# A linear-attention block one pipeline step shorter: values one step behind the exponents, two weight buffers instead of three

## The chip, the cores and the metric

The kernel runs on one core of a Trainium2 chip. The metric is the time of one execution on the device in microseconds.

## The reference

A decoder of four layers works on x of 8 batch rows x 256 tokens x 256 features. Each layer adds an attention, a cross-attention and a feed-forward part, each to a layer-normalised x. Only the first attention of layer 0 matters here:

```
x = x + L0_attn(layernorm(x), in_proj, conv_w, dt_bias, A_log, L, D, norm_w, out_proj)
```

It is a log-linear attention in the manner of a state-space layer, with 32 heads of 64 features, 128 states and 15 levels of a Fenwick partition. A projection gives a gate z (2048 features), the inner input X with B and C (2304 features, passed through a causal convolution of four taps and silu), and for each head a step size and the level scales. For each head, the token-by-token weights are the product of C and B, the exponential of a sum of decays, and the level's scale; the output is those weights times X, plus D times X, gated with silu(z), root-mean-square normalised over 2048 features and projected back to 256.

## The kernel before

All work is float32. Function `layer0_attn` writes one long program for each engine; semaphores tie the programs together, and each engine keeps strictly to its written order. The loop runs over steps s. A step handles one pair of heads of one batch row: 8 rows x 16 pairs = 128 pairs (`PAIRS`). `a` (or `at`) is the position s % 16 in the batch row. While row rho-1 goes through its 16 pairs, the projections, the convolution and the decays of row rho are made in the same steps; the table `A_AT` says which of these items stand in which position. The sixteen steps before s = 0 make the first row's inputs.

TensorE does in step s, in this order: `exponents(s)` (L2498, L2501: the exponents of a pair, into the two banks of the ring `rs`), `values(s - 2)` (L2516, L2518, L2522: weights times X, both heads, into the one bank `y_bank`), in even steps `picks(s + 2)` (L2487: the decays of two pairs into the ring `rv`), and then the items of `items_at(s)`:

- X: projection of a chunk of the input (L2415), 9 per batch row
- D: decays (L2423); QK: products of C and B (L2437); TU, TN: transposes of the scan's results (L2444); XT: transposes of the convolved input (L2431)
- Z: gate products (L2454), two items in positions 3, 7, 11, 15
- O: output product of four pairs (L2463), at the end of positions 2, 6, 10, 14
- SS: the squares summed over partitions (L2472), at the end of position 3

These items share three banks in turn, in the order of the list `order`: an item waits until the one three before it has been emptied, by ScalarE or VectorE.

ScalarE does `exps(s)` (L2554, L2555: exp into a buffer of `ex`), then bias passes and first taps of X (L2576, L2589), at position 4 exp and ln of the step sizes (L2647, L2650), the square of two finished pairs (L2624) in even steps, silu (L2596) and gates (L2612), and at position 4 a Sqrt (L2667). A change of function may need a table load.

VectorE does `masked_rows(s + 2)` (L2724, into `ru`), `gated(s - 2)` (L2743: y bank times gate, into `yzT`), `attend(s)` (L2733: ex times the C-B products), in even steps `values(s // 2)` (L2704, into `xs`), then by position: magnitude, softplus (L2753), products (L2781 to L2785), scan (L2759 to L2773), direct (L2792), levels, offset, biases, the convolution (L2715), `output` (L2817), `mean_square` and `finish` (L2829 to L2834). GpSimd only adds squares (L2679).

Waits around the change: `values(g)` on TensorE waits for `attend(g)`, `xs` and, as there is one y bank, for gated(g-1):

```python
if g:
    pe.wait_ge(sig("yz"), g)
...
pe.wait_ge(sig("att"), g + 1)
pe.wait_ge(sig("xs"), g // 2 + 1)
```

Of the kernel before, what the change touches and what calls it, by code (L numbers as in the profile page):

```python
# [18 lines left out]
P = 128  # L19
B, T, D = 8, 256, 256  # L20
# [12 lines left out]
ACT = mybir.ActivationFunctionType  # L33
# [2215 lines left out]
def layer0_attn(c):  # L2249
# [17 lines left out]
    NPX, NPH = MX // 2, H // 2  # L2267
    PAIRS = B * NPH
    GRP = 4
    NZ, NY = 8, 6  # L2270

# [4 lines left out]
    SILU_AT = {3: (0, 1), 7: (2,), 11: (3, 4, 5), 15: (6, 7, 8)}  # L2276
    FIRST, LAST = -NPH, PAIRS + 6

    def items_at(s):

        rho, a = s // NPH + 1, s % NPH
        keys = [("XT", rho - 1, p) for p in (6, 7, 8)] if a == 0 and 1 <= rho <= B else []
        if rho < B:
            keys += [(what, rho, n) for what, n in A_AT.get(a, [])]
        if a == 3 and rho >= 2:
            keys.append(("SS", rho - 2, 0))
        if a % GRP == 2 and 0 <= s - 6 and s - 6 < PAIRS:
            keys.append(("O", (s - 6) // GRP, 0))
        if a % GRP == 3 and 0 <= s + 1 < PAIRS:
            keys += [("Z", s + 1, 0), ("Z", s + 3, 0)]  # L2290
        return keys
# [7 lines left out]
    with ExitStack() as stack:  # L2299
        sb = c.tiles(stack, "L0a")  # L2300
# [26 lines left out]
        nb, coef = ([sb(f"{n}{i}", [P, TB, H]) for i in range(2)] for n in ("nb", "coef"))  # L2327
# [3 lines left out]
        ru = [sb(f"ru{i}", [P, 2, T]) for i in range(2)]  # L2331
        ex = [sb(f"ex{i}", [P, 2, 3 * P]) for i in range(3)]
        xs = [sb(f"xs{i}", [P, TB, T]) for i in range(2)]
# [29 lines left out]
        with nc.Block() as block:  # L2363
# [33 lines left out]
            def _(pe):  # L2397
# [105 lines left out]
                def values(g):  # L2503
# [8 lines left out]
                    pe.wait_ge(sig("xs"), g // 2 + 1)  # L2512
                    e = ex[g % 3]
                    of = lambda j, t: x[:, t, (2 * i + j) * HD:(2 * i + j + 1) * HD]
# [11 lines left out]
                for s in steps:  # L2526
                    if 0 <= s < PAIRS:
                        exponents(s)
                    if 2 <= s <= PAIRS + 1:
                        values(s - 2)  # L2530
                    if s % 2 == 0 and 0 <= s + 2 < PAIRS:
                        picks(s + 2)
                    for what, rho, n in items_at(s):
                        if what in ("TU", "TN"):
                            turn_rows(what, rho, n)
                        else:
                            {"X": project, "D": decays, "XT": turn, "QK": inner, "Z": gate, "O": output, "SS": squares}[what](rho, n)

            @block.scalar
            def _(act):  # L2540
# [5 lines left out]
                def exps(g):  # L2546
                    r, i = divmod(g, NPH)
                    if i == 0:
                        act.wait_ge(sig("nb"), r + 1)
                    if g >= 3:  # L2550
                        act.wait_ge(sig("valued"), g - 2)
                    for j in range(2):
                        bank, h = rs.take(act), 2 * i + j
                        a(ex[g % 3][:, j, 0:T], bank[:, 0:T], ACT.Exp, bias=nb[r % 2][:, 0, h:h + 1])  # L2554
                        rs.empty(a(ex[g % 3][:, j, T:3 * P], bank[:, T:3 * P], ACT.Exp, bias=nb[r % 2][:, 1, h:h + 1]))  # L2555

# [69 lines left out]
                for s in steps:  # L2626
# [6 lines left out]
                    if rho < B:  # L2633
# [18 lines left out]
                        if at == 6:  # L2652
                            act.wait_ge(sig("floored"), rho + 1)
                            a(sp[:, 0], sp[:, 0], ACT.Ln).then_inc(sig("logs"), 1)
                            a(sp[:, 1], sp[:, 1], ACT.Ln).then_inc(sig("logs"), 1)
                    if s % 2 == 0 and 0 <= s - 4 < PAIRS:
                        square(s - 4)
                    if at in SILU_AT:
# [3 lines left out]
                        if 0 <= s + 1 < PAIRS:  # L2662
                            gates(s + 1)
                            gates(s + 3)
                    if at == 4 and rho >= 2:
                        act.wait_ge(sig("mean_sq"), rho - 1)
                        a(ss[:, :, 2], ss[:, :, 1], ACT.Sqrt).then_inc(sig("rms"), 1)  # L2667

            @block.gpsimd
            def _(pool):  # L2670
# [10 lines left out]
                for s in steps:  # L2681
                    if s % 2 == 0 and 0 <= s - 4 < PAIRS:
                        add_squares(s - 4)

            @block.vector
            def _(dve):
# [43 lines left out]
                def attend(g):  # L2730

                    dve.wait_ge(rs.emptied, 2 * (g + 1))
                    vec.tensor_tensor(ex[g % 3][:], ex[g % 3][:], qk[g // NPH % 2][:].unsqueeze(1).to_broadcast([P, 2, 3 * P]),  # L2733
                                      ALU.mult).then_inc(sig("att"), 1)
# [101 lines left out]
                for s in steps:  # L2836
                    rho, at = s // NPH + 1, s % NPH
                    if 0 <= s + 2 < PAIRS:
                        masked_rows(s + 2)
                    if 2 <= s <= PAIRS + 1:  # L2840
                        gated(s - 2)
                    if 0 <= s < PAIRS:
                        attend(s)
                    if s % 2 == 0 and 0 <= s < PAIRS:
                        values(s // 2)
                    if rho < B:
# [16 lines left out]
                        if at in CONV_AT:  # L2863
                            convolve(rho, CONV_AT[at])
                    if at % GRP == 2 and 0 <= s - 6 < PAIRS:
                        output((s - 6) // GRP)
                    if at == 3 and rho >= 2:
                        mean_square(rho - 2)
                    if at == 5 and rho >= 2:
                        finish(rho - 2)  # L2870
# [167 lines left out]
```

## Time and profile before

| what | us |
|---|---|
| median of 3 runs | 4094.19 |
| lowest, highest | 4092.01, 4094.95 |
| the profiled execution, its own time | 4094.19 |
| its span, first to last instruction | 4092.4 |
| TensorE matmul busy | 3091.0 (76%) |
| VectorE busy | 2400.1 (59%) |
| ScalarE busy | 1718.0 (42%) |
| mean granted TensorE clock | 0.875 of full |
| the steps of `layer0_attn` in the span, about | 97 to 1061 |

The profile gives for each engine when an instruction began and how long it took, and puts idle time down to the engine that released it. PE is TensorE, PEld its weight loads, DVE VectorE, ACT ScalarE, POOL GpSimd. L2516 is line 2516 of the kernel. The chain that ended last covers only the last stage of this long kernel, so the stages must be read from the timeline.

### The profile page before, as it was taken

The page shows a single profiled execution, that of the slowest core. Times are in us where ns is not written, and L with a number is a line of the kernel's source. Part 1 is how long each engine was busy: PE and PEld are TensorE (multiplying, and loading weights), DVE is VectorE, ACT ScalarE, POOL GpSimd, SP SyncE. Part 2 cuts the span into 40 slices and gives each one's busy share as a digit, 9 for nine tenths or more (in the row PEclk, how much of TensorE's full clock was granted, in tenths as well). Part 3 has the DMA queues.
Part 4 walks back from the last instruction along what each step waited for, and adds up shares of the span by engine and source line. Part 5 has one row for each costly group of instructions (what it writes and reads, how often), then busy time and mean ns, then how long its engine had stood idle before and what let it go on. Part 6 is the DMA issues. An engine that isn't in the chain of part 4 may idle for free. (4 is left out here: it accounts for less than half of the span.)

```text
span 4092.4 us, 55297 instructions
## 1 busy us (share of the span) xinstructions
PE 3091.0 (76%) x18773; PEld 2227.0 (54%) x18773; DVE 2400.1 (59%) x5103; ACT 1718.0 (42%) x4137; POOL 733.5 (18%) x855
## 2 busy tenths in 40 slices
PE   5999999999677982776777571696596438998787
PEld 4777777777565671444444331444495325555575
DVE  6766676665466326566666779797214665555423
ACT  4666666665321221565566330403232124555321
POOL 0000000001011423343334100000110002233332
PEclk8999999999887996888888885798697779999898
DMA  3110111110101581000000000000592000000376
GB/s 105 44 35 27 42 42 34 34 32 26 37 1 70 192 298 59 1 1 13 16 6 1 24 0 0 3 0 11 210 345 101 0 25 1 1 1 1 118 238 217
DMA packets 96624, 247.13 MB, mean 60 GB/s; under 512 B 15936, under 2 KB 62272, under 8 KB 91360
## 3 DMA queue, kind: packets, MB, share of 16 engines
q1 hardware_dynamic: 87520, 219.82, 15.8%
q0 software_dynamic: 8688, 23.78, 1.5%
q8 instruction: 151, 2.47, 0.2%
q14 instruction: 121, 0.99, 0.1%
q10 hardware_dynamic: 144, 0.07, 0.0%
HBM read 204.47 MB, written 39.15 MB: 60 GB/s over the span
## 5 line engine op out<-in xcount | busy, mean ns | idle before, releaser
L2679 POOL TENSOR_TENSOR L0a_sum_sq<-L0a_sum_sq,L0a_sq 128x512 f32<-128x512 f32 x56 | 79.3, 1416 | 978.6 <-ACT L0a_sq L2624 978.6
L1103 POOL TENSOR_TENSOR L3x_p<-L3x_p,L3x_rsum 128x512 f32<-128x512 f32 x128 | 133.0, 1040 | 562.4 <-DVE L3x_rsum L1184 562.4
L2715 DVE SCALAR_TENSOR_TENSOR L0a_xf<-L0a_xc,L0a_conv,L0a_xf 128x256 f32<-128x256 f32 x432 | 191.4, 512 | 53.7 <-ACT L0a_xf L2589 52.5
L2724 DVE TENSOR_TENSOR L0a_ru<-bank,L0a_um 128x512 f32<-128x512 f32 x128 | 88.2, 689 | 181.3 <-PE bank L2487 159.6
L1165 DVE SCALAR_TENSOR_TENSOR L3x_s<-bank,L3x_bias 128x512 f32<-128x512 f32 x128 | 86.5, 681 | 157.9 <-PE bank L949 157.9
L2554 ACT ACTIVATE L0a_ex<-bank,L0a_nb 128x256 f32<-128x256 f32 x256 | 121.0, 472 | 125.5 <-PE bank L2501 123.4
L1103 POOL TENSOR_TENSOR L1x_p<-L1x_p,L1x_rsum 128x512 f32<-128x512 f32 x128 | 132.9, 1040 | 193.6 <-DVE L1x_rsum L1184 193.6
L1756 PE MATMUL bank<-L2a_half,L2a_diag 128*128 128x512 f32 x328 | 144.2, 601 | 27.9 <-ACT L2a_diag L1739 27.9
L2415 PE MATMUL bank<-x_feat,L0a_wx 128*128 128x256 f32 x576 | 144.2, 398 | 17.2 <-DMA L0a_wx<-in_L0a_wx 13.3
L1107 POOL TENSOR_TENSOR L1a_p<-L1a_p,L1a_rsum 128x128 f32<-128x128 f32 (+1 forms) x256 | 124.0, 506 | 153.5 <-DVE L1a_rsum L1184 148.8
L2501 PE MATMUL bank<-L0a_ru,L0a_vm 128*128 128x256 f32 x512 | 151.3, 420 | 0.0
L230 ACT ACT_TABLE_LOAD x7 | 9.0, 1283 | 338.9 <-PEq L56 338.9
L960 PE MATMUL bank<-ident,L1x_p 128*128 128x128 f32 x512 | 88.2, 312 | 79.2 <-POOL L1x_p L1103 45.8
L1165 DVE SCALAR_TENSOR_TENSOR L1x_s<-bank,L1x_bias 128x512 f32<-128x512 f32 x128 | 86.0, 675 | 97.2 <-PE bank L949 97.2
L1059 ACT ACTIVATE L1x_p<-L1x_s,L1x_nmax 128x256 f32<-128x256 f32 x256 | 126.9, 500 | 12.6 <-DVE L1x_nmax L1177 12.1
L2415 PEld LDWEIGHTS bank<-x_feat,L0a_wx 128*128 128x128 f32 x576 | 108.1, 195 | 43.2 <-DMA L0a_wx<-in_L0a_wx 13.6
L2498 PE MATMUL bank<-L0a_R,L0a_pick 32*128 32x128 f32 x512 | 95.7, 306 | 41.5 <-ACT L0a_ex L2555 41.3
L2733 DVE TENSOR_TENSOR L0a_ex<-L0a_ex,L0a_qk 128x768 f32<-128x768 f32 x128 | 123.1, 962 | 6.2 <-ACT L0a_ex L2555 5.8
L2454 PE MATMUL bank<-x_feat,L0a_wz 128*128 128x256 f32 x512 | 119.7, 385 | 2.4 <-DVE L0a_yacc L2817 2.4
L1756 PEld LDWEIGHTS bank<-L2a_half,L2a_diag 128*128 128x128 f32 x328 | 62.5, 191 | 108.2 <-issue 76.9
L960 PE MATMUL bank<-ident,L1a_p 128*128 128x128 f32 x384 | 67.2, 300 | 71.6 <-POOL L1a_p L1107 46.6
L960 PEld LDWEIGHTS bank<-ident,L1x_p 128*128 128x128 f32 x512 | 62.2, 156 | 106.0 <-DVE L1x_pT L1153 41.7
(715 smaller groups left out, 8408.1 us busy)
## 6 DMA issues: line engine op xcount, KB each, us to landing
L2f_wt<-in_L2f_w SPq DMA_DIRECT2D x23, 2180.0 KB, 10.5
L0f_wt<-in_L0f_w SPq DMA_DIRECT2D x39, 898.0 KB, 5.9
L3f_wt<-in_L3f_w SPq DMA_DIRECT2D x39, 768.0 KB, 6.0
L0a_wx<-in_L0a_wx SPq DMA_DIRECT2D x72, 256.0 KB, 3.1
L0a_wz<-in_L0a_wz SPq DMA_DIRECT2D x32, 512.0 KB, 4.4
L0f_xs<-rows_by_expert SPq DMA_DIRECT2D x39, 128.5 KB, 3.7
L3f_xs<-rows_by_expert SPq DMA_DIRECT2D x39, 128.5 KB, 3.1
rows_by_expert<-L0f_zeros SPq DMA_DIRECT2D x4, 1028.0 KB
```

The costliest lines, as they stand in the source:

```text
L960: last = nc.tensor.transpose(bank[:, to * P:(to + 1) * P], p_sb[j % NP][:, b * P:(b + 1) * P], c.ident[:])
L1059: nc.scalar.activation(p_sb[g % NP][:, at:at + nk], s_sb[g % NSB][:, at:at + nk], ACT.Exp, bias=nmax[r % 2][:, i, e:e + 1], accum_out=rsum ...
L1103: last = nc.gpsimd.tensor_tensor(both, both, rsum[r % 2][:, i, :].unsqueeze(2).to_broadcast([P, S, NK]), ALU.mult)
L1107: last = nc.gpsimd.tensor_tensor(one, one, rsum[r % 2][:, i, e:e + 1].to_broadcast([P, nk]), ALU.mult)
L1165: ins = vec.scalar_tensor_tensor(out=s[:], in0=bank[:, 0:W], scalar=scale, in1=bias[r % 2][:].rearrange("p t s -> p (t s)"), op0=ALU.mult, ...
L1756: last = nc.tensor.matmul((odd_banks(k) if i == 1 else both_banks(k))[q][:], diag[:, k, n, :], moved(i, k, j)[:, q * 4:(q + 1) * 4, :], st ...
L2415: last = mm(bank[:, j * T:(j + 1) * T], wx[q % 3][:, k, j * P:(j + 1) * P], x(k), start=(k == 0), stop=(k == KD - 1))
L2454: last = mm(bank[:, d * T:(d + 1) * T], wz[b % 2][:, k, i * P:(i + 1) * P], x(k), start=(k == 0), stop=(k == KD - 1))
L2501: rs.fill(mm(within, vm[:], ru[g % 2][:, j, :].rearrange("p (b t) -> p b t", b=2), start=True, stop=True))
L2554: a(ex[g % 3][:, j, 0:T], bank[:, 0:T], ACT.Exp, bias=nb[r % 2][:, 0, h:h + 1])
L2715: vec.scalar_tensor_tensor(out=xf[q % 4][:, j, :], in0=xc[q % 3][:, j, i:i + T], scalar=conv[:, 2 * p + j, i:i + 1], in1=xf[q % 4][:, j, : ...
L2733: vec.tensor_tensor(ex[g % 3][:], ex[g % 3][:], qk[g // NPH % 2][:].unsqueeze(1).to_broadcast([P, 2, 3 * P]), ALU.mult).then_inc(sig("att" ...
```

## The change

Everything is in `layer0_attn`. `values` runs one step behind `exponents` instead of two; VectorE's order in a step becomes masked rows, attend, xs (made one step pair earlier), gated(s - 1). `ex` has two buffers instead of three, `zT` six instead of eight. The square moves to odd steps. O stands in positions 1, 5, 9, 13 at the front of the items, SS in position 2, mean_square in 2, Sqrt in 3, finish in 4. The loop has one step less.

```diff
-    NZ, NY = 8, 6
+    NZ = NY = 6
...
-    FIRST, LAST = -NPH, PAIRS + 6
+    FIRST, LAST = -NPH, PAIRS + 5
...
+        if a % GRP == 1 and 0 <= s - 5 and s - 5 < PAIRS:
+            keys.append(("O", (s - 5) // GRP, 0))
         if rho < B:
             keys += [(what, rho, n) for what, n in A_AT.get(a, [])]
-        if a == 3 and rho >= 2:
+        if a == 2 and rho >= 2:
             keys.append(("SS", rho - 2, 0))
-        if a % GRP == 2 and 0 <= s - 6 and s - 6 < PAIRS:
-            keys.append(("O", (s - 6) // GRP, 0))
...
-        ex = [sb(f"ex{i}", [P, 2, 3 * P]) for i in range(3)]
+        ex = [sb(f"ex{i}", [P, 2, 3 * P]) for i in range(2)]
...
-                    e = ex[g % 3]
+                    e = ex[g % 2]
...
-                    if 2 <= s <= PAIRS + 1:
-                        values(s - 2)
+                    if 1 <= s <= PAIRS:
+                        values(s - 1)
...
-                    if g >= 3:
-                        act.wait_ge(sig("valued"), g - 2)
+                    if g >= 2:
+                        act.wait_ge(sig("valued"), g - 1)
...
-                    if s % 2 == 0 and 0 <= s - 4 < PAIRS:
-                        square(s - 4)
+                    if s % 2 == 1 and 0 <= s - 3 < PAIRS:
+                        square(s - 3)
...
-                    if at == 4 and rho >= 2:
+                    if at == 3 and rho >= 2:
                         act.wait_ge(sig("mean_sq"), rho - 1)
                         a(ss[:, :, 2], ss[:, :, 1], ACT.Sqrt).then_inc(sig("rms"), 1)
...
-                    if 2 <= s <= PAIRS + 1:
-                        gated(s - 2)
                     if 0 <= s < PAIRS:
                         attend(s)
-                    if s % 2 == 0 and 0 <= s < PAIRS:
-                        values(s // 2)
+                    if s % 2 == 0 and 0 <= s + 2 < PAIRS:
+                        values((s + 2) // 2)
+                    if 1 <= s <= PAIRS:
+                        gated(s - 1)
...
-                    if at % GRP == 2 and 0 <= s - 6 < PAIRS:
-                        output((s - 6) // GRP)
-                    if at == 3 and rho >= 2:
+                    if at % GRP == 1 and 0 <= s - 5 < PAIRS:
+                        output((s - 5) // GRP)
+                    if at == 2 and rho >= 2:
                         mean_square(rho - 2)
-                    if at == 5 and rho >= 2:
+                    if at == 4 and rho >= 2:
                         finish(rho - 2)
```

## Rows read from the trace of the kernel before

**Rows 1.** The timeline of TensorE: start us, duration us, engine, line, operation, count.
```profile
329.96 3.72 PE L2463 MATMUL bank<-L0a_wout,L0a_yzT 128*128 128x256 f32 x16
...
340.20 0.71 PE L2498 MATMUL bank<-L0a_R,L0a_pick 32*128 32x128 f32 x4
...
341.89 0.65 PE L2516 MATMUL bank<-L0a_ex,ctx_feat 128*64 128x256 f32 x4
...
343.13 1.13 PE L2487 MATMUL bank<-L0a_R,L0a_pick 32*128 32x256 f32 x8
344.19 1.53 PE L2431 MATMUL bank<-ident,L0a_xf 128*128 128x128 f32 x12
...
371.64 0.95 PE L2472 MATMUL bank<-L0a_ones,L0a_sum_sq 128*128 128x1 f32 x8
372.45 3.70 PE L2454 MATMUL bank<-x_feat,L0a_wz 128*128 128x256 f32 x16
```

**Rows 2.** Waits of TensorE: total us, times, longest us.
```profile
PE bank L2498 <- ACT L0a_ex L2555: 41.3, 8, 5.8
...
PE bank L2454 <- DVE L0a_yacc L2817: 2.4, 6, 0.4
```

**Rows 3.** Stretches: length, busy PE, PEld, DVE, ACT, POOL (count), PE clock, DMA.
```profile
340.20:465.66 125.46, 118.79 (x741) 90.62 (x740) 84.25 (x153) 82.76 (x169) 10.18 (x7) 0.97 0.12 37
376.08:390.12 14.04, 8.25 (x66) 6.02 (x65) 7.52 (x12) 13.93 (x23) 0.00 (x0) 0.95 0.00 0
390.12:395.71 5.59, 5.59 (x25) 3.76 (x25) 5.04 (x11) 3.40 (x8) 0.00 (x0) 0.51 0.02 4
```

**Rows 4.** The timeline of TensorE, positions 6 and 7.
```profile
390.12 1.32 PE L2498 MATMUL bank<-L0a_R,L0a_pick 32*128 32x128 f32 x4 [5.79 <-ACT L0a_ex L2555]
...
393.38 1.12 PE L2516 MATMUL bank<-L0a_ex,ctx_tok 128*64 128x256 f32 x4
...
395.71 1.13 PE L2487 MATMUL bank<-L0a_R,L0a_pick 32*128 32x256 f32 x8
...
404.67 1.99 PE L2415 MATMUL bank<-x_feat,L0a_wx 128*128 128x256 f32 x8 [0.32 <-DVE L0a_coef L2792]
```

**Rows 5.** The timeline of VectorE, positions 0 and 4 to 6.
```profile
344.30 0.69 DVE L2724 TENSOR_TENSOR L0a_ru<-bank,L0a_um 128x512 f32<-128x512 f32 x1 [6.34 <-PE bank L2487]
...
384.50 2.36 DVE L2753 SCALAR_TENSOR_TENSOR L0a_sp<-L0a_pre,L0a_sp 128x1024 f32<-128x1024 f32 x2 [1.42 <-ACT L0a_sp L2650]
...
388.46 0.69 DVE L2724 TENSOR_TENSOR L0a_ru<-bank,L0a_um 128x512 f32<-128x512 f32 x1
...
391.51 1.22 DVE L2759 TENSOR_TENSOR L0a_pre<-L0a_sp 128x1024 f32<-128x1024 f32 x1
...
399.15 0.17 DVE L2829 RECIPROCAL L0a_ss<-L0a_ss 128x2 f32<-128x2 f32 x1
...
401.56 0.68 DVE L2724 TENSOR_TENSOR L0a_ru<-bank,L0a_um 128x512 f32<-128x512 f32 x1
402.56 0.42 DVE L2743 TENSOR_TENSOR L0a_yzT<-bank,L0a_zT 128x256 f32<-128x256 f32 x1 [0.31 <-DVE L0a_ru L2724]
402.90 0.95 DVE L2733 TENSOR_TENSOR L0a_ex<-L0a_ex,L0a_qk 128x768 f32<-128x768 f32 x1
403.77 0.68 DVE L2704 TENSOR_TENSOR L0a_xs<-ctx_tok,L0a_coef 128x512 f32<-128x512 f32 x1
```

**Rows 6.** The timeline of ScalarE, position 4.
```profile
379.83 0.38 ACT L2555 ACTIVATE L0a_ex<-bank,L0a_nb 128x128 f32<-128x128 f32 x1
...
385.79 0.62 ACT L2624 ACTIVATE L0a_sum_sq<-L0a_yzT 128x512 f32<-128x512 f32 x1
386.43 1.28 ACT L2667 ACT_TABLE_LOAD   x1
...
387.95 1.28 ACT L2554 ACT_TABLE_LOAD   x1
```

**Rows 7.** The timeline of VectorE, position 14, whose E begins at 451.43.
```profile
452.95 2.47 DVE L2715 SCALAR_TENSOR_TENSOR L0a_xf<-L0a_xc,L0a_conv,L0a_xf 128x256 f32<-128x256 f32 x6 [1.72 <-ACT L0a_xf L2589]
```

More of the change, by code:

```diff
@@ L2549, in exps @@
                         act.wait_ge(sig("nb"), r + 1)
-                    if g >= 3:
-                        act.wait_ge(sig("valued"), g - 2)
+                    if g >= 2:
+                        act.wait_ge(sig("valued"), g - 1)
                     for j in range(2):
                         bank, h = rs.take(act), 2 * i + j
-                        a(ex[g % 3][:, j, 0:T], bank[:, 0:T], ACT.Exp, bias=nb[r % 2][:, 0, h:h + 1])
-                        rs.empty(a(ex[g % 3][:, j, T:3 * P], bank[:, T:3 * P], ACT.Exp, bias=nb[r % 2][:, 1, h:h + 1]))
+                        a(ex[g % 2][:, j, 0:T], bank[:, 0:T], ACT.Exp, bias=nb[r % 2][:, 0, h:h + 1])
+                        rs.empty(a(ex[g % 2][:, j, T:3 * P], bank[:, T:3 * P], ACT.Exp, bias=nb[r % 2][:, 1, h:h + 1]))
                 def decays(rho, n):
@@ L2681, in _ @@
                 for s in steps:
-                    if s % 2 == 0 and 0 <= s - 4 < PAIRS:
-                        add_squares(s - 4)
+                    if s % 2 == 1 and 0 <= s - 3 < PAIRS:
+                        add_squares(s - 3)
             @block.vector
@@ L2732, in attend @@
                     dve.wait_ge(rs.emptied, 2 * (g + 1))
-                    vec.tensor_tensor(ex[g % 3][:], ex[g % 3][:], qk[g // NPH % 2][:].unsqueeze(1).to_broadcast([P, 2, 3 * P]),
+                    vec.tensor_tensor(ex[g % 2][:], ex[g % 2][:], qk[g // NPH % 2][:].unsqueeze(1).to_broadcast([P, 2, 3 * P]),
                                       ALU.mult).then_inc(sig("att"), 1)
```

## The prediction

> **What bounds the kernel now.** I looked first at the stretches of one execution to find where the changed block lies. The attention block of layer 0 runs its 128 head-pair steps from about 97 us to 1061 us; nothing outside that block is touched, so only these 964 us are at stake. The rows are of block 2, the sixteen steps of batch row 2 (steps 32 to 47), 125.46 us from 340.20 to 465.66 [rows 3]. Block 0 has no Sqrt, SS or finish, blocks 1 to 6 are alike, block 7 has no projections. I call the steps of a block a0 to a15, and their stages on TensorE E (exponents), V (values), K (picks).
>
> The TensorE timeline comes next [rows 1]. E takes 1.69 us (340.20 to 341.89), V 1.24, K 1.06; the output product O 3.72, the squares SS 0.81 (371.64 to 372.45). In most steps the next E begins when the last product ends: TensorE is the bound. The exceptions are one place. In the waits [rows 2], TensorE waits 41.3 us, 8 times, for the exponentials of ScalarE; seven of these are in a6, up to 5.8 us. The stretches show why [rows 3]: from 376.08 to 390.12 TensorE is busy 8.25 of 14.04 us and ScalarE 13.93. Behind that hole the clock granted is 0.51 of full, so 1.2 GHz, for 5.59 us. From there the VectorE timeline is packed [rows 5]: softplus, products, scan, finish, masked rows, attend. The first input projection of a7 waits 0.32 us for VectorE's coefficients [rows 4]. So each block is TensorE-bound outside a4 to a7, and inside it ScalarE and then VectorE lead. The question is what the change does to those chains and to the links between V and VectorE.
>
> **The parts of the change.** Removed: one buffer of ex, two of zT, one step at the end. No instruction is added to a batch row, so TensorE's own work per row does not change. Everything is order and waits.
>
> 1. *O goes from the end of a2, a6, a10, a14 to the front of the items of a1, a5, a9, a13.* In a1 and a2 the sum is equal. In a5 it falls into the 5.79 us hole [rows 4]; 3.7 us of TensorE work moves out of a6. This is worth something only if TensorE decides when a7's and a8's work starts, and there VectorE does. I count 0; if the cover were wrong it would be 7 blocks x 3.72 = 26 us of gain.
>
> 2. *ScalarE in a3.* SS now precedes the second input projection (X2), so the bias pass of X2 is 0.81 us later. The square comes in odd steps: 0.64 us (385.79 to 386.43) moves from a4 to a3. The Sqrt of the finish, with its own table load, moves from a4 to a3: 1.52 us (386.43 to 387.95) [rows 6]. ScalarE is busy without a gap there, so the exps of a4 and the Ln after them come 0.81 + 0.64 + 1.52 = 2.97 us later. The exps of a5 come only 0.81 later, since the moved work no longer stands ahead of them. The Trainium skill (ScalarE: Activation LUTs, What ACT_TABLE_LOAD costs) states a drain of about 1.38 us beside each load of 1.28. Load and Sqrt together take 1.52 us here, so no drain is seen; by the page the moved Sqrt would be 1.38 us longer, and the whole sum about 8 us larger (six blocks).
>
> 3. *VectorE in a4 and a5* [rows 5]. Softplus begins at 384.50 + 2.97 = 387.47; until masked rows it takes 3.96 as before: 391.43. Now finish stands here, moved from a5 to a4: 399.15 to 401.56 = 2.41, giving 393.84. Masked rows 1.00 (401.56 to 402.56), attend 0.87 (402.90 to 403.77) and gated 0.34 (402.56 to 402.90) follow, and scan starts at 396.05 instead of 391.51. Scan takes 7.64 (399.15 - 391.51): 403.69. The moved output add is 0.69 (one operation of 128x512 like masked rows): 404.38.
>
> 4. *values(s-1) instead of values(s-2).* This is the main cost. V of pair s is now in step s+1, and it waits for attend(s) and, since there is one y bank, for gated(s-1); both are now in VectorE's step s, in the order masked rows, attend, xs (even steps), gated. Before, a whole step lay between. In a6: 404.38 + 1.00 masked rows + 0.87 attend + 0.68 xs + 0.52 for gated with its signal (0.42, and 0.1 from the end of an operation to what it releases, my allowance) = 407.45. Then V 1.24, and X3 starts at 408.69 where it was 404.67 [rows 4]: 4.0 later. Before, the gate products of six blocks waited 0.4 us each for output's bank [rows 2], which is gone: 3.6 per block. TensorE meanwhile has done its a6 and the E of a7 by about 401.1 and stands still for some 6 us.
>
> 5. *The clock.* Behind 5.79 us of idling the two stages E and V took 3.26 and 2.33 us (390.12, 393.38, 395.71) where they take 1.69 and 1.24 at full clock: 2.65 us lost. In the kernel before nobody waited for that. Now the slow stretch would lie on V, X3 and the gates, which decide: 2.65 per block. Bounds: 0 (the clock holds) and twice this.
>
> 6. *Light steps.* In a14 TensorE has only E, V, K: 4.0 us, and wants V of pair 14 at 4.0 + 1.69 = 5.7 us after the step's start. The last convolution now ends a13's items, and in the kernel before it ends (455.42) 4.0 us after the E of a14 [rows 7]; output adds 0.69, then masked rows 1.0, attend 0.87, xs 0.68, gated 0.52: 7.8. A stall of 2.1 us. In a10, with X6, V is wanted at 7.54: 0.2. The odd steps and a0, a2, a8, a12 have 0.9 us to spare or more.
>
> 7. *Block 7* has no projections, so all even steps are light. Masked rows start 4.10 after E (344.30 - 340.20, behind picks) [rows 1, 5]: V is ready at 4.10 + 1.0 + 0.87 + 0.68 + 0.52 = 7.2, wanted at 5.7: 1.5 us in each of a6, a8, a10, a12. In a2, with SS, it is 0.6. In a4 exps end 4.1 + 2.16 us after the step's start (in block 2 380.21 - 376.08, and then Sqrt and square ahead of them) [rows 3, 6], V at 8.3: 2.6. Together 9.2; the shorter drain gives back about 0.5, because one V less than before stands behind the last E: 8.7.
>
> 8. *ex 3 to 2, zT 8 to 6*: exps(g) waits for V of pair g-2, which is done in the step before exps' own exponents: 0. The gates of s+3 wait for gated(s-2), in VectorE's step s-1, and have the step's gate products before them, sixteen matmuls like O's, 3.7 us: 0. If either bound, the wait would be of the size of one gated, 0.4 us, 32 times: 14 us.
>
> **Sum.** Blocks 1 to 6: 6 x (3.6 + 2.65 + 2.1 + 0.2) = 51.3. Block 0: 0.64 for the square, and from the scan's end to X3 now 0.69 + 1.00 + 0.87 + 0.68 + 0.52 + 1.24 = 5.0 where it was 404.67 - 401.56 = 3.1 behind finish, 1.9; 0.64 + 1.9 + 2.65 + 2.3 = 7.5. Block 7: 8.7. Together 67.5, say 67 us. The profiled execution took 4094.19 us (its span is 4092.4, 1.8 lie around it), which is also the median of the three runs. 4094.2 + 67 = 4161.
>
> **Rivals.**
> *The hole is filled, faster.* O does 3.7 us of work while TensorE waits for a5's exponentials; the clock stays at 2.4 GHz. For it: the hole is real. Against: the coefficient wait of 0.32 us, and VectorE nearly solid from 388 to 405. It decides if VectorE reaches gated of a6 before about 402. Result 4094.2 - 26 = 4068. Chance 0.12.
> *The log chain is absorbed, slower by less.* If finish and Sqrt fell into gaps (VectorE idles 1.42 before softplus), only the short steps would cost: 7 x 2.3 + 8.7 = 25, 4119. Chance 0.15.
> *The clock holds.* All chains, but full clock behind the wait: 67 - 7 x 2.65 = 48, 4142. Chance 0.13.
> *No effect.* Slack everywhere, TensorE bound throughout, within 8 us of 4094. The row says against it that a14's V is wanted 2 us before it can be. Chance 0.05.
> *The slow clock costs twice*, 4161 + 18.6 = 4180. Chance 0.05.
> *The moved Sqrt costs a longer switch.* If ScalarE stood still once more around the load in its new place, by as much as another load, it would be 6 x 1.28 = 8 more, 4169; the 1.52 us of the rows speaks against it. Chance 0.05. The drain of the Trainium skill's page on ScalarE (ScalarE: Activation LUTs) would be such a case.
> The forecast itself: 0.45, alone 4145 to 4180.
>
> **How the numbers follow.** A measurement of this kernel can tell about 0.2%, 8 us, from no change. Faster 0.12, same 0.05, the others, slower, 0.83. The range leaves out the filled hole and half of no effect below and reaches past the doubled clock cost above: 4090 to 4190.
>
> **What would show it.** The profile after should have: TensorE waiting before V (values, line of the first y-bank product) for gated, once per block by 5 to 6 us and once by about 2; the wait of exponents for exps down from 5.8 to about 2 us; granted clock near 0.5 at a7; scan in blocks 1 to 6 starting some 4.5 us later after a0 than now; a block of about 134 us instead of 125.5; block 7 about 9 us longer. I am wrong if TensorE's y-bank wait is short in a6, if the period falls, or if finish and Sqrt show idle time beside them.

## The result and the profile after

| kernel | median, us | lowest to highest | ratio to before, 95% interval |
|---|---|---|---|
| before, beside it | 4093.1 (4 runs) | 4090.56 to 4094.95 | |
| changed | 4166.73 (4 runs) | 4165.12 to 4168.31 | 1.0177 [1.0161, 1.0193] |
| changed, once more (`e1_again`) | 4166.56 | 4164.71 to 4169.36 | 1.0187 [1.0172, 1.0202] |

The change makes the kernel 73 us slower; 67 were forecast. The profiled execution that the rows of this section come from took 4203.87 us, is not among the four, and has a span of 4200.3 us; 36 us of that lie behind the changed block, in the expert stages, and a second profiled execution (`e1_again`, span 4164.1) does not have them. Inside the block the two agree within 0.5 us.

Where the block ends shows in the last of the eight additions of its result to x: shortest, median and longest duration in ns, then first and last start in us. First the kernel before, then the second execution of the changed kernel.

```profile
L2834 DVE TENSOR_TENSOR x_res<-x_res,L0a_y x8: 691/691/693, 275.5 to 1062.6; 128x512 f32<-128x512 f32 x8
```

```profile
L2834 DVE TENSOR_TENSOR x_res<-x_res,L0a_y x8: 692/1635/1637, 277.4 to 1145.2; 128x512 f32<-128x512 f32 x8
```

The block ends 82.6 us later, not 67, while the whole execution takes 4164.1 - 4092.4 = 71.7 more. So the program behind the block, which nobody touched, ran 10.9 us shorter in this pair of executions. One pair is no price for it: in the profiles of the other edited kernels below that same stretch takes from 1 us more to 11 us less than in the kernel before, and in the first profile of the changed kernel 25.8 more.

The waits of TensorE in the block, against [rows 2]: the wait for the exponentials went from 41.3 to 13.8 us, the wait before V for VectorE's gated went from 2.4 (five times) to 81.7 (79.8 in the second execution).

```profile
PE bank L2516 <- DVE L0a_yzT L2743: 81.7, 42, 5.9
PE bank L2498 <- ACT L0a_ex L2555: 13.8, 13, 1.3
```

Block 2, and two stretches behind waits, against [rows 3]: the block is 136.29 us where it was 125.46; TensorE is busy 6.0 us longer for the same matmuls, and its mean clock is 0.92 where it was 0.97. The first stretch lies at the lower clock (0.51), the second in part (0.70).

```profile
361.01:497.30 136.29, 124.81 (x742) 95.05 (x741) 86.09 (x153) 82.66 (x169) 10.56 (x7) 0.92 0.11 34
...
416.94:434.00 17.06, 15.51 (x65) 11.11 (x66) 16.50 (x32) 4.64 (x7) 0.00 (x0) 0.51 0.00 0
492.10:497.30 5.20, 5.20 (x19) 4.04 (x17) 0.65 (x2) 3.08 (x6) 1.44 (x1) 0.70 0.01 3
```

The timeline of TensorE in positions 6 to 8 and 14 to 15 of that block, which starts at 361.01. V of pair s stands in step s+1; the three V (L2516) below are V5, V6 and V14.

```profile
411.71 1.01 PE L2498 MATMUL bank<-L0a_R,L0a_pick 32*128 32x128 f32 x4 [0.94 <-ACT L0a_ex L2555]
...
416.94 1.12 PE L2516 MATMUL bank<-L0a_ex,ctx_tok 128*64 128x256 f32 x4 [3.15 <-DVE L0a_yzT L2743]
...
427.95 1.12 PE L2516 MATMUL bank<-L0a_ex,ctx_tok 128*64 128x256 f32 x4 [1.55 <-DVE L0a_yzT L2743]
...
430.29 3.72 PE L2415 MATMUL bank<-x_feat,L0a_wx 128*128 128x256 f32 x8
433.84 3.62 PE L2454 MATMUL bank<-x_feat,L0a_wz 128*128 128x256 f32 x16
437.39 0.71 PE L2498 MATMUL bank<-L0a_R,L0a_pick 32*128 32x128 f32 x4
...
482.34 0.71 PE L2498 MATMUL bank<-L0a_R,L0a_pick 32*128 32x128 f32 x4
...
490.76 0.65 PE L2516 MATMUL bank<-L0a_ex,ctx_tok 128*64 128x256 f32 x4 [3.18 <-DVE L0a_yzT L2743]
...
492.10 5.26 PE L2454 MATMUL bank<-x_feat,L0a_wz 128*128 128x256 f32 x16
497.30 0.71 PE L2498 MATMUL bank<-L0a_R,L0a_pick 32*128 32x128 f32 x4
```

Behind the wait of 3.15 us everything runs at 1.2 GHz until 433.8: X3 (430.29) takes 3.72 us, where [rows 4] have 1.99. Behind the wait of 3.18 us the sixteen gate products take 5.26 us, where [rows 1] have 3.70.

The timeline of VectorE in the same places, against [rows 5, 7]: finish (from 412.09) now stands ahead of the scan (from 416.81), and output (424.44) ahead of masked rows and attend of V6.

```profile
408.13 2.36 DVE L2753 SCALAR_TENSOR_TENSOR L0a_sp<-L0a_pre,L0a_sp 128x1024 f32<-128x1024 f32 x2 [2.36 <-ACT L0a_sp L2650]
...
412.09 0.17 DVE L2829 RECIPROCAL L0a_ss<-L0a_ss 128x2 f32<-128x2 f32 x1
...
413.21 1.64 DVE L2834 TENSOR_TENSOR x_res<-x_res,L0a_y 128x512 f32<-128x512 f32 x1
...
416.81 1.21 DVE L2759 TENSOR_TENSOR L0a_pre<-L0a_sp 128x1024 f32<-128x1024 f32 x1
...
424.44 0.69 DVE L2817 COPY L0a_yacc<-bank 128x512 f32<-128x512 f32 x1
...
427.48 0.42 DVE L2743 TENSOR_TENSOR L0a_yzT<-bank,L0a_zT 128x256 f32<-128x256 f32 x1
...
483.87 3.48 DVE L2715 SCALAR_TENSOR_TENSOR L0a_xf<-L0a_xc,L0a_conv,L0a_xf 128x256 f32<-128x256 f32 x6 [5.39 <-ACT L0a_xf L2589]
```

GpSimd's two additions in these places lie over two of the durations above. The first stands over the addition to x (1.64 us instead of 0.69), the second over the six operations of the last convolution (3.48 us instead of 2.47 in [rows 7]).

```profile
412.85 1.45 POOL L2679 TENSOR_TENSOR L0a_sum_sq<-L0a_sum_sq,L0a_sq 128x512 f32<-128x512 f32 x1 [31.55 <-ACT L0a_sq L2624]
...
484.83 1.44 POOL L2679 TENSOR_TENSOR L0a_sum_sq<-L0a_sum_sq,L0a_sq 128x512 f32<-128x512 f32 x1 [20.55 <-ACT L0a_sq L2624]
```

The durations of those six operations apart (shortest, median, longest in ns) show that one of them alone was held up, by 1.0 us. Over the whole block 28 of the 378 operations of the convolution are held up like this; in the kernel before it is 14.

```profile
L2715 DVE SCALAR_TENSOR_TENSOR L0a_xf<-L0a_xc,L0a_conv,L0a_xf x6: 472/481/1490, 483.9 to 486.9; 128x256 f32<-128x256 f32 x6
```

ScalarE around the moved Sqrt, against [rows 6]:

```profile
399.67 1.28 ACT L2667 ACT_TABLE_LOAD   x1
...
401.19 1.28 ACT L2554 ACT_TABLE_LOAD   x1
```

Load and Sqrt together cost 1.52 us here as they did there. The drain of about 1.38 us beside a load, of which the Trainium skill speaks (ScalarE: Activation LUTs, What ACT_TABLE_LOAD costs), shows in neither place.

From one E to the next, the steps of block 2 add up as follows (us):

| positions | before | after | difference |
|---|---|---|---|
| a0 to a3 | 35.9 | 35.8 | -0.1 |
| a4 to a7 | 34.6 | 40.6 | +6.0 |
| a8 to a11 | 28.3 | 29.1 | +0.8 |
| a12 to a15 | 26.6 | 30.8 | +4.2 |

Blocks 0 to 7 take 127.4, 136.0, 136.3, 136.4, 136.5, 136.5, 136.5 and 89.2 us, where they took 117.6, six times 125.4 to 125.8, and 81.2 (the last of them up to its last E): 9.8 + 65.2 + 8.0 = 83.0, less 1.2 behind the last E, where one V less stands. These 81.8 us are what the sum of the prediction was made for. Step 0 begins 0.4 us later than before, which gives 82.2 here; the second execution has 82.6.

### The profile page after: what moved, and what is told of

Read it like the earlier page. It is cut to its first block and busy times, and to the rows that moved or that the text cites. A ratio compares the mean times of both kernels' runs of the same rounds, so it can differ in the third digit from the quotient of the medians.

```text
span 4200.3 us, 55306 instructions
## 1 busy us (share of the span) xinstructions
PE 3126.8 (74%) x18773; PEld 2247.3 (54%) x18773; DVE 2413.4 (57%) x5103; ACT 1716.0 (41%) x4136; POOL 738.6 (18%) x855
## 3 DMA queue, kind: packets, MB, share of 16 engines
q8 instruction: 151, 2.47, 0.2%
## 5 line engine op out<-in xcount | busy, mean ns | idle before, releaser
L2715 DVE SCALAR_TENSOR_TENSOR L0a_xf<-L0a_xc,L0a_conv,L0a_xf 128x256 f32<-128x256 f32 x432 | 205.5, 544 | 114.9 <-ACT L0a_xf L2589 113.7
L2415 PE MATMUL bank<-x_feat,L0a_wx 128*128 128x256 f32 x576 | 154.7, 419 | 17.0 <-DMA L0a_wx<-in_L0a_wx 13.5
L2576 ACT ACTIVATE L0a_xc<-bank,L0a_bx 128x256 f32<-128x256 f32 x144 | 60.4, 470 | 200.8 <-PE bank L2415 200.8
L2415 PEld LDWEIGHTS bank<-x_feat,L0a_wx 128*128 128x128 f32 x576 | 117.0, 209 | 44.7 <-DMA L0a_wx<-in_L0a_wx 13.7
L2454 PE MATMUL bank<-x_feat,L0a_wz 128*128 128x256 f32 x512 | 129.1, 409 | 0.0
L2463 PE MATMUL bank<-L0a_wout,L0a_yzT 128*128 128x256 f32 x512 | 120.4, 389 | 0.6 <-DVE L0a_yzT L2743 0.6
L1756 PEld LDWEIGHTS bank<-L2a_half,L2a_diag 128*128 128x128 f32 x328 | 62.5, 191 | 108.4 <-issue 77.0
L960 PE MATMUL bank<-ident,L1a_p 128*128 128x128 f32 x384 | 67.0, 300 | 71.7 <-POOL L1a_p L1107 46.8
```

The costliest lines, as they stand in the source:

```text
L960: last = nc.tensor.transpose(bank[:, to * P:(to + 1) * P], p_sb[j % NP][:, b * P:(b + 1) * P], c.ident[:])
L1756: last = nc.tensor.matmul((odd_banks(k) if i == 1 else both_banks(k))[q][:], diag[:, k, n, :], moved(i, k, j)[:, q * 4:(q + 1) * 4, :], st ...
L2415: last = mm(bank[:, j * T:(j + 1) * T], wx[q % 3][:, k, j * P:(j + 1) * P], x(k), start=(k == 0), stop=(k == KD - 1))
L2454: last = mm(bank[:, d * T:(d + 1) * T], wz[b % 2][:, k, i * P:(i + 1) * P], x(k), start=(k == 0), stop=(k == KD - 1))
L2715: vec.scalar_tensor_tensor(out=xf[q % 4][:, j, :], in0=xc[q % 3][:, j, i:i + T], scalar=conv[:, 2 * p + j, i:i + 1], in1=xf[q % 4][:, j, : ...
```

## The experiments

**Once more.** The changed kernel unedited: are the 36 us behind the block part of it?

> The changed kernel once more. Its one profiled execution so far was 37 us longer than the timed ones, so a second profile is wanted. If the cost sits in the changed block alone, the block (from the first exponents to the last finish) is 70 to 83 us longer than before here too, the rest of the span is within a few us of before, and the median is 4166 within 4 us. If the rest of the kernel was what made the first profile long, the extra 37 us are not seen again.

4166.56 us, block longer by 82.6, the 36 us gone. The block is some 14 us dearer than forecast. Beside it the kernel before took 4089.1, so the whole is 77 us longer by these runs and 74 by the first ones: 5 to 9 us less than the block.

**finish and Sqrt away from the scan.** Two kernels, against the changed one; with two accumulators the finish may come later. `e2_late_finish` has the Sqrt in position 8 and the finish in 9, `e6_finish_12` in 11 and 12.

```diff
-        yacc, y = sb("yacc", [P, TB, D]), sb("y", [P, TB, D])
+        yacc, y = [sb(f"yacc{i}", [P, TB, D]) for i in range(2)], sb("y", [P, TB, D])
...
-                    if at == 3 and rho >= 2:
+                    if rho >= 2 and at == (11 if rho <= B else 3):
...
-                    if at == 4 and rho >= 2:
+                    if rho >= 2 and at == (12 if rho <= B else 4):
```

> The changed kernel with Sqrt at position 8 and finish at position 9 of a block (a second yacc buffer makes that possible), so that neither stands in the chain from the logarithms to attend of a6. My theory (the chain over ScalarE's a3 and VectorE's a4 costs): the exps and Ln of a4 come 1.5 us earlier, the scan 4 to 5 us earlier, X3 of a7 the same; blocks 1 to 6 shorter by 4 to 5 us, the whole 4138 to 4143. Rival (finish and Sqrt fell into gaps and only the place of values costs): less than 5 us gained, 4162 to 4167.

> The changed kernel with Sqrt at position 11 and finish at position 12. With 8 and 9, a5 to a8 were 3.3 us shorter but V of pair 10 came late and a11 longer by the same 3.3, since output and finish stood ahead of attend in a step without spare time. Position 12 has spare time. Theory (the finish is worth 3.3 us in a4 to a7 and costs nothing at 12): a block 133.2 us, 6 x 3.3 = 20 us less, about 4147. Rival (a block falls back to 136.5 whatever is taken out, because the slow clock grows again): 4162 to 4168.

`e2_late_finish`: 4166.05 us, 1.0183 [1.0166, 1.0201], no gain; missed. Its a4 to a7 are 3.4 us shorter (V6 comes 63.8 us after the block's start instead of 66.9), but a11 is 3.4 longer. The timeline of TensorE there:

```profile
459.58 0.65 PE L2516 MATMUL bank<-L0a_ex,ctx_tok 128*64 128x256 f32 x4 [2.45 <-DVE L0a_yzT L2743]
...
461.00 5.18 PE L2454 MATMUL bank<-x_feat,L0a_wz 128*128 128x256 f32 x16
```

Finish in a9 made VectorE late for V10, behind a step that O has left as it has left a14: the wait grew from 0.74 to 2.45 us and the gate products behind it ran slow, 5.18 us. `e6_finish_12`, with the finish in a heavy step: 4149.77 us, 1.0144 [1.0128, 1.0161], blocks of 133.1. So finish and Sqrt in a3 and a4 cost 17 us over a place where TensorE has work enough beside them.

**gated ahead of attend.** VectorE's order put back to gated first; values still one behind.

```diff
+                    if 1 <= s <= PAIRS:
+                        gated(s - 1)
                     if 0 <= s < PAIRS:
                         attend(s)
...
-                    if 1 <= s <= PAIRS:
-                        gated(s - 1)
```

> The changed kernel with VectorE's order in a step as masked rows, gated(s-1), attend, xs, so that V waits for attend only and not for gated behind xs. My theory (V to gated to V over the one y bank is the link that sets V of a5, a6, a10, a14 and of the light steps): 0.9 to 1.0 us less in a6 and a14, up to 0.7 in a10, about 1 in each even step of block 7: 7 x 2.5 + 7 = 24 us less, 4142. Rival (V is late because attend is late, whatever comes behind it, and the clock decides): less than 8 us.

4158.73 us, 1.0157 [1.0139, 1.0176]: 8 us, a third of what was expected and the edge of the rival's range. The waits of TensorE in the block; "issue" is waiting that the profile puts down to no engine:

```profile
PE bank L2516 <- DVE L0a_ex L2733: 43.6, 25, 4.1
PE bank L2516 <- DVE L0a_yzT L2743: 20.1, 6, 3.4
...
PE bank L2516 <- issue: 3.6, 2, 2.5
```

The sum fell only from 79.8 to 67.3; most of it changed its name. V needs both operations of VectorE, and whichever stands second releases it.

**Work in the wait of a14 to a15.** Twelve matmuls into the bank that the gate products are about to overwrite keep TensorE busy while it waits for gated; `e5_fill_half` has six. What they write is overwritten.

```diff
+                    if i == 14 and g + 2 < PAIRS:
+                        spare = claim(("Z", g + 2, 0))
+                        for _ in range(12):
+                            mm(spare[:, 0:T], wout[:, 0, 0:P], c.xT[:, 0, 0:T], start=True, stop=True)
```

> The changed kernel with twelve extra matmuls of 128x256 (2.8 us at full clock, their result is overwritten) on TensorE in a15, in the wait ahead of V of pair 14. In the changed kernel the gate products after that wait take 5.3 us, where they take 3.7 at full clock. Theory (the idle stretch lets the clock fall and the price is paid behind it): the gate products of a15 take 3.7 again, 1.6 us less in each of 7 blocks, 11 us less in all, 4156. Rival (the products are slow for another reason, or the extra work is itself in the way): no gain, or up to 5 us more.

> As the run with twelve extra matmuls in a15, but with six. The timeline counted two records for each float32 matmul, so twelve took 5.3 us and pushed V of pair 14 1.9 us back; six take 2.65 and fit into the wait of 3.2. Theory (the clock is the price of that wait): V of pair 14 where it is in the changed kernel, the gate products behind it 3.7 us instead of 5.3, a block 134.9 instead of 136.5 us, the whole 11 us less, about 4155. Rival: the block stays 136.5.

Twelve: 4175.32 us, 1.0204 [1.0188, 1.0219]: no gain, and by the medians 9 us lost, though the interval still meets that of the changed kernel. The timeline of TensorE shows that they were too many; it has two records for each of these matmuls:

```profile
488.59 5.34 PE L2510 MATMUL bank<-x_feat,L0a_wout 128*128 128x256 f32 x24
493.87 0.65 PE L2520 MATMUL bank<-L0a_ex,ctx_tok 128*64 128x256 f32 x4
...
495.10 3.72 PE L2454 MATMUL bank<-x_feat,L0a_wz 128*128 128x256 f32 x16
```

They take 5.34 us where the wait was 3.18, so V14 is 1.9 us later; but the gate products behind them are back at 3.72 us. Six fit:

```profile
480.83 2.75 PE L2510 MATMUL bank<-x_feat,L0a_wout 128*128 128x256 f32 x12
...
485.41 3.72 PE L2454 MATMUL bank<-x_feat,L0a_wz 128*128 128x256 f32 x16
```

4155.07 us, 1.0158 [1.0141, 1.0175], a14 and a15 together 13.3 us instead of 15.0. Useless work makes the kernel 11 us faster by the medians, and the trace shows the clock's share of the light step: 5.26 - 3.72 = 1.54 us a block. That 7 x 1.6 is also the gain of the whole is in part luck. In the profile a4 to a7, where nothing was put, are shorter too (39.2 us in block 2 instead of 40.6), blocks 0 to 6 together by 18 us; block 7 and the stages behind take 10 of them back. Why the slow stretch of a4 to a7 came out otherwise was not found.

**O back at the end of a2, a6, a10, a14**, its output one position later on VectorE; all else as changed.

```diff
-        if a % GRP == 1 and 0 <= s - 5 and s - 5 < PAIRS:
-            keys.append(("O", (s - 5) // GRP, 0))
...
+        if a % GRP == 2 and 0 <= s - 6 and s - 6 < PAIRS:
+            keys.append(("O", (s - 6) // GRP, 0))
...
-                    if at % GRP == 1 and 0 <= s - 5 < PAIRS:
-                        output((s - 5) // GRP)
+                    if at % GRP == 2 and 0 <= s - 6 < PAIRS:
+                        output((s - 6) // GRP)
```

> The changed kernel with the output products O and their adds back at the end of positions 2, 6, 10, 14 (one step more at the end, as before). Values stay one step behind. Theory (light even steps leave V no time): with 3.7 us of O in a14 and a10 the waits before V of pairs 14 and 10 go, 2.7 + 1.5 + 0.7 us, and 0.7 of output in front of masked rows of a6; the even steps of block 7 are no longer light, 8 us. 7 x 5.3 + 8 = 45 us less, about 4121; the wait before V of pair 6 stays. Rival (the values' place alone costs, O is neutral): less than 10 us.

4114.33 us, 1.0056 [1.004, 1.0073]: 52 of the 73 us go with the place of O. The wait before V falls from 79.8 to 17.4 us, while the wait for the exponentials rises again, from 13.9 to 34.6. Positions 8 to 11 and 12 to 15 take 28.3 and 26.6 us, what they took before the change: a10 and a14 are no longer light.

**The late finish in the kernel before.** Is finish dear only in its new place?

```diff
-                    if at == 4 and rho >= 2:
+                    if rho >= 2 and at == (11 if rho <= B else 4):
...
-                    if at == 5 and rho >= 2:
+                    if rho >= 2 and at == (12 if rho <= B else 5):
```

(with two accumulators as above, and `zT` of six)

> The kernel before (values two steps behind, O at 2, 6, 10, 14) with Sqrt at 11 and finish at 12, a second yacc buffer, and zT of six buffers as in the changed kernel. Theory (ScalarE and VectorE lead in a4 to a7 in the kernel before as well): the hole before E of a6 shrinks by 1.5 us, the input projection of a7 no longer waits; 2 to 2.5 us less in 6 blocks, 13 us less than before, and zT costs nothing. Rival (TensorE bounds there, or six zT buffers cost): the same as before or up to 10 us more.

4077.4 us, 0.9961 [0.9948, 0.9974]. This is the fastest of all versions; a4 to a7 take 32.4 us instead of 34.6. The wait for exponentials in it:

```profile
PE bank L2498 <- ACT L0a_ex L2555: 31.4, 8, 5.2
```

Against 41.3 before: the Sqrt and its table load lay in the chain to the exponentials there too.

**O early in that kernel**, in a1, a5, a9 and a13, with values two behind. The edit puts O behind the other items of these positions, where the change has it in front of them; in a5, which has no other item, that is the same.

```diff
-        if a % GRP == 2 and 0 <= s - 6 and s - 6 < PAIRS:
-            keys.append(("O", (s - 6) // GRP, 0))
+        if a % GRP == 1 and 0 <= s - 5 and s - 5 < PAIRS:
+            keys.append(("O", (s - 5) // GRP, 0))
```

> The kernel before with finish at 12 (as the run before_finish_12, 4077) and now also O at the front of positions 1, 5, 9, 13, values still two steps behind. This is the rival of the filled hole, on its own: O of a5 stands in the wait before E of a6. With finish gone VectorE is ahead, so TensorE's own work should decide a6 to a8. If the filled hole is real: 3.7 us less in 7 blocks and no slow clock in a6, 26 to 30 us less than 4077, about 4050. If VectorE's chain still leads: 0 to 8 us less. If light even steps cost as in the changed kernel (they should not, V has a step of slack): up to 20 us more.

4102.25 us, 1.0022 [1.0012, 1.0031]; expected was a gain, it is 25 us slower than `e8_before_finish_12`. The waits of TensorE, and the O of a5 in its timeline:

```profile
PE bank L2463 <- DVE L0a_yzT L2743: 62.4, 25, 6.5
```

```profile
393.52 6.17 PE L2463 MATMUL bank<-L0a_wout,L0a_yzT 128*128 128x256 f32 x16 [5.71 <-DVE L0a_yzT L2743]
```

O then multiplies what gated made in this same step, so the hole is there as before, in front of O, and O itself runs mostly at the low clock (6.17 us instead of 3.72; granted 0.59 of full). With values two behind, an early O takes what is only just made; the place of O and the distance of values have to be chosen together.

**Squares back in even steps**, SS and mean square back in position 3, on top of `e6_finish_12`; GpSimd's additions go with them.

```diff
-        if a == 2 and rho >= 2:
+        if a == 3 and rho >= 2:
...
-                    if s % 2 == 1 and 0 <= s - 3 < PAIRS:
-                        square(s - 3)
+                    if s % 2 == 0 and 0 <= s - 4 < PAIRS:
+                        square(s - 4)
```

> The changed kernel with finish at 12 (as finish_12, 4150) and the squares back in even steps, SS back in position 3. In the changed kernel GpSimd's add of a13 runs while VectorE convolves, and one of the six convolution operations takes 1.5 us instead of 0.48. Theory (the two hold each other up, and the convolution of a13 is in the way of V of pair 14): the six operations of a14's start 2.5 us instead of 3.5, V of pair 14 1.0 us earlier; X2's bias pass and square 1.4 us earlier in a3, and V of pair 6 with them. 7 x 1.0 + 7 x 1.4 = 17 us less, about 4133. Rival (the long operation has another cause): only the 1.4, 10 us less, and the operation stays at 1.5.

4129.95 us, 1.0085 [1.0071, 1.0099]: 20 us better. The last convolution and the addition of GpSimd beside it, first in `e6_finish_12`, then here:

```profile
476.46 3.48 DVE L2715 SCALAR_TENSOR_TENSOR L0a_xf<-L0a_xc,L0a_conv,L0a_xf 128x256 f32<-128x256 f32 x6 [3.67 <-ACT L0a_xf L2589]
...
477.42 1.44 POOL L2679 TENSOR_TENSOR L0a_sum_sq<-L0a_sum_sq,L0a_sq 128x512 f32<-128x512 f32 x1 [20.54 <-ACT L0a_sq L2624]
```

```profile
470.16 2.47 DVE L2715 SCALAR_TENSOR_TENSOR L0a_xf<-L0a_xc,L0a_conv,L0a_xf 128x256 f32<-128x256 f32 x6 [2.77 <-ACT L0a_xf L2589]
472.55 0.68 DVE L2818 TENSOR_TENSOR L0a_yacc<-L0a_yacc,bank 128x512 f32<-128x512 f32 x1
...
472.37 1.39 POOL L2679 TENSOR_TENSOR L0a_sum_sq<-L0a_sum_sq,L0a_sq 128x512 f32<-128x512 f32 x1 [8.41 <-ACT L0a_sq L2624]
```

With the addition behind the convolution it takes 2.47 us again, and the operation that lies beside GpSimd's addition now, 0.68 us, is not stretched; one of its inputs comes from a PSUM bank. That fits the Trainium skill (SBUF — State Buffer, SBUF: two separate sides): GpSimd and a VectorE operation with two inputs from SBUF exclude each other for a whole instruction.

The collisions are halved, not gone: 14 of the 378 operations of the convolution are held up, as in the kernel before, and in a5 an addition now lies over the last operation of the scan, 2.26 us instead of 1.23:

```profile
409.04 2.26 DVE L2773 TENSOR_TENSOR L0a_gcT<-L0a_gcT,L0a_gend 128x1024 f32<-128x1024 f32 x1
```

Nor is the gain the same in each block: blocks 1 to 6 take 127.5, 130.1, 131.5 and the same three again. Behind the same wait of 2.28 us before V14 the gate products ran at the full clock in blocks 1 and 4 and at the low one in 3 and 6 (granted 1.00 over them in block 1, 0.64 in block 3). Here they are in block 1 and block 3:

```profile
348.69 3.72 PE L2454 MATMUL bank<-x_feat,L0a_wz 128*128 128x256 f32 x16
...
608.26 5.69 PE L2454 MATMUL bank<-x_feat,L0a_wz 128*128 128x256 f32 x16
```

So of the 20 us the last convolution explains 1.0 us a block, some 7 in all. The rest comes from an earlier V6 (by 1.3 us), an a11 shorter by 0.8, and from where the slow stretches fell; these were not priced apart.

**Only values near.** The last kernel with O back too; against the kernel before there remain values one behind, the order of VectorE, two buffers of ex and six of zT, and the late finish.

> The changed kernel with O at 2, 6, 10, 14, squares even, SS at 3, finish at 12: against before_finish_12 (4077) only values(s-1), the two ex buffers and VectorE's order in a step are left of the change. Theory (the near values cost by themselves where VectorE is late, in a6 only): the wait before V of a5 and a6 stays, 2 to 4 us a block over 4077's 123.2, block 7 about 2 more, the whole 4092 to 4105. Rival (without the other moves the near values are free): 4077 within 8.

4094.17 us, 0.9998 [0.9989, 1.0008]: in the range, and O's place costs 36 us here. But the near values do not cost what was expected, where it was expected: against `e8_before_finish_12` blocks 1 to 6 are 0.4 us longer on average, not 2 to 4, and block 7 is 12 us longer (94.4 instead of 82.2), not 2.

In block 2 the place of O costs 3.4 us in a4 to a7 and 2.1 in a12 to a15. The timeline of TensorE in positions 5 to 8 of block 2, first with O early, then with O back:

```profile
400.75 1.02 PE L2498 MATMUL bank<-L0a_R,L0a_pick 32*128 32x128 f32 x4 [0.64 <-ACT L0a_ex L2555]
...
414.85 1.12 PE L2516 MATMUL bank<-L0a_ex,ctx_tok 128*64 128x256 f32 x4 [6.96 <-DVE L0a_yzT L2743]
...
417.17 3.78 PE L2415 MATMUL bank<-x_feat,L0a_wx 128*128 128x256 f32 x8
...
424.49 0.71 PE L2498 MATMUL bank<-L0a_R,L0a_pick 32*128 32x128 f32 x4
```

```profile
388.29 1.32 PE L2498 MATMUL bank<-L0a_R,L0a_pick 32*128 32x128 f32 x4 [4.27 <-ACT L0a_ex L2555]
...
402.02 0.65 PE L2516 MATMUL bank<-L0a_ex,ctx_tok 128*64 128x256 f32 x4 [0.27 <-DVE L0a_yzT L2743]
...
408.63 0.71 PE L2498 MATMUL bank<-L0a_R,L0a_pick 32*128 32x128 f32 x4
```

O early fills the hole before the exponents (4.27 us fall to 0.64). But VectorE is the one who decides V6, and it is no sooner for that (V6 comes 62.5 us after the block's start, with O back 62.1): TensorE comes early and waits 6.96 us instead of 0.27, and now it is V6, X3 (417.17, at a granted clock of 0.50) and the gates that run behind a wait: from V6 to the next E 424.49 - 414.85 = 9.64 us, with O back 408.63 - 402.02 = 6.61. The 3.03 us between them are the price. Where the wait stays before the exponents, the slow stretch (0.50 in the 4.7 us behind it) falls on work for which nobody waits.

**The order once more.** That kernel with gated ahead of attend.

> The kernel e11_only_values_near with one more thing put back: VectorE does gated of the pair before ahead of attend. What then still differs from e8_before_finish_12 (4077.4 us) is only that values stand one step behind exponents, and ex has two buffers. Theory (the distance costs through the wait for gated): in e11 TensorE waited 14.0 us, 16 times, for gated before V; the order should take most of it away, since gated then ends 0.9 to 1.6 us earlier in the step; total 4083 to 4089, and the wait under 6 us. Rival 1 (the wait only changes its releaser, to attend, as it did in e3_gated_first): 4091 to 4097, the waits for gated and attend together still about 12 us. Rival 2 (the distance costs nothing of its own, only the order did): 4075 to 4080.

4090.69 us, 0.9995 [0.9986, 1.0004], which the intervals do not tell from 4094.17. The waits before V:

```profile
PE bank L2516 <- issue: 6.0, 6, 2.6
PE bank L2516 <- DVE L0a_ex L2733: 5.1, 6, 1.3
PE bank L2516 <- DVE L0a_yzT L2743: 3.5, 2, 2.4
```

14.6 us in all, where the kernel ahead had 14.0, though 6.0 of them are put down to no engine: nearest to rival 1 of the expectation. What is left against `e8_before_finish_12`, 13 us, belongs to values one step behind with two buffers of ex (and xs made one pair earlier). In the two profiles some 7 us lie in blocks 1 to 6 and 7.6 in block 7 (89.8 us against 82.2).

## Why the prediction was right or wrong

The sign and most of the mechanism held: 4161 was forecast, 4166.7 measured, and the waits came where they were looked for. But the block, for which alone the sum was made, is 81.8 us longer, not 67.5; that the total is nearer is luck, since the stages behind the block ran 5 to 9 us shorter by the medians. Step by step:

1. *O into the hole, 0.* Mis-stated. As a saving it is indeed nothing. But undoing it alone gives back 52 us, and 36 once the rest is mended. It causes two of the costs that stand under other numbers: it moves the low clock onto V6 and X3 (step 5), and it makes a10 and a14 light (step 6). The prediction puts the main cost on values one step behind (step 4); with O back they cost 17 us with their order and buffers, the place of O twice that.
2. *ScalarE, +2.97.* Right. Softplus starts 47.12 us after the block's start, 44.30 before (384.50 - 340.20): +2.82, the load and Sqrt again 1.52.
3. *VectorE, scan +4.54.* Right: scan starts 55.80 after the block's start where it was 51.31, +4.49. Three small misses cancel: softplus 0.15 earlier, finish 2.68 instead of 2.41, masked rows, attend and gated together 0.17 shorter. The 2.41 itself was no clean price: GpSimd's addition lay over finish in the kernel before too, and where it does not (`e6_finish_12`, 468.94 to 470.66) finish takes 1.72. `e6_finish_12` prices finish and Sqrt, the larger part of steps 2 and 3, at 17 us, and V6 comes 3.1 us earlier in it.
4. *V6 waits for attend and gated.* Right in time: 427.95 - 361.01 = 66.94 after the block's start, forecast 67.25. Wrong in form: the wait was to be one of 5 to 6 us; it came as 3.15 before V5 and 1.55 before V6, since gated, for which V5 waits, stood behind finish. In blocks 3, 4 and 6 the second wait is 4.3, and a4 to a7 take the same 40.7 to 40.8 us: VectorE sets V6, wherever TensorE waits.
5. *The clock behind it, 2.65.* Right in size. Steps 4 and 5 together had the E of a8 6.25 later; it came 76.38 after the block's start where it was 70.53: 5.85. `e11_only_values_near` shows the price alone, 3.03.
6. *Light steps, 2.1 and 0.2.* This term failed: 4.2 and 0.8. The convolution was to end 4.0 us after the E of a14 and ended 5.0 after, because the moved squares brought GpSimd's addition onto it; V14 was to come 7.8 us after that E and came 8.42 after. The prediction moves the squares on ScalarE (step 2) and puts their addition on GpSimd at nothing. And the clock was counted once a block, but the wait of 3.18 us had its own slow stretch, 1.54 us on the gate products. Six blocks x 2.7 = 16 us, less 2 for steps 4 and 5 (6 x 0.4), are the 14 that were missing; blocks 0 and 7 missed by 2 each, in opposite directions.
7. *Block 7, 8.7:* 8.0, less 1.2 behind the last E: 6.8. *Block 0, 7.5:* 9.8. There a1 is 1.4 longer (4.86 instead of 3.42), as V of the first pair now stands in it, which the sum leaves out; a4 to a7 are 3.4 longer and the light steps 5.0, where 2.3 was forecast.
8. *Buffers, 0.* No wait of its size was seen for ex or zT. Six buffers of zT did not keep `e8_before_finish_12` from being the fastest; two of ex were not tried apart from values one behind.

Of the rivals, the filled hole (4068) did happen as to the filling, and still cost time. The clock did not hold (0.51 behind the wait), finish and Sqrt did not fall into gaps (scan 4.49 later), and the Sqrt's longer switch did not occur. A second price of the clock came, as the rival of 4180 had it, but in a14 to a15 and of 1.54 us, not of 2.65 in a7. One by one, from the changed kernel: finish and Sqrt 17 us, squares and SS 20, O 36, the near values with their order and buffers 17, to 4077; the kernel before lies 16 above that, as its own Sqrt stands in ScalarE's chain to the exponentials (a5 is 1.5 us longer) and its finish in VectorE's. The order matters: O undone first gives 52.

What stays open: whether a second y bank would save the near values; two y buffers in one PSUM bank and filler products into the y bank were not tried. That the untouched later stages run shorter behind the changed block (by 3 to 11 us in every profile with an early O or near values but the first, where `e8_before_finish_12`, which has neither, takes 1 more) is measured but not explained; with one profile of most kernels it may be scatter. Nor is it explained why the clock fell behind a wait of 2.28 us in some blocks of `e10_squares_even` and not in others.

## What to carry to other kernels

Filling an engine's wait with work taken from further on only moves the wait, if another engine decides the next thing; here the wait then lay directly ahead of work that decides, and the low clock behind it cost time that it had not cost before. Before shifting work out of a step, ask what will stand between the next wait and its release. And count each operation that is moved against everything that runs beside it in its new place, the little engine's additions too.

## What the runs showed of the hardware

- One VectorE operation of 128x256 that reads twice from SBUF takes 0.48 us alone and 1.49 us beside a GpSimd addition of 128x512 (1.44 us); an addition of 128x512 takes 0.69 and 1.64, one of 128x1024 1.23 and 2.26. An operation with one input from PSUM (0.68 us) was not stretched.
- Six useless matmuls of 128x256 (2.75 us) in a wait of 3.18 us brought the gate products behind it from 5.26 back to 3.72 us; the kernel went from 4166.6 to 4155.1.
- The granted clock was 0.51 over the 17 us behind a wait of 3.15 us, and 0.70 and 0.71 over the sixteen gate products behind waits of 3.18 and 2.45 us (`e2_late_finish`). Behind a wait of 2.28 us (`e10_squares_even`) the same products took 3.72 us in two blocks and 5.69 in two others.
